# A third expert tile in step 20, routing ahead of the expert work in every step, and two adding scatters moved into the tail

## The chip, the cores and the metric

One core of a Trainium2 chip runs the kernel. Times are device microseconds of one execution; a kernel's time is the median of its runs. The profile is that of one execution.

## The reference

The input x has 3125 rows of 256 f32 values, and there are 50,000 edges, sorted by target, each with a weight. Two layers follow one another, each with a residual:

```python
x = x + gnn(layernorm(x))      # agg + h @ w_own + bias, agg = sum over edges of weight * (h @ w_nbr)[src]
x = x + moe(layernorm(x))      # 8 experts, the best 2 of each row
# moe: logits = z @ Wr + br; top 2 of softmax, renormalised
#      xe = norm(z) * ln_g[e] + ln_b[e];  h = gelu(xe @ W1[e] + b1[e]);  y = h @ W2[e] + b2[e]
#      out = sum of the two weighted y
```

Each expert has 256 to 1024 to 256 columns. Every row thus goes through two experts, 6250 row visits in all.

## The kernel before, in words

The rows are cut into NT = 25 blocks of 128. The edges are cut into NG = 49 groups of 8 chunks of 128 edges; block t needs groups 2t and 2t+1. Each engine runs its own program written out by hand, in order, and the engines meet only in semaphores. 24 steps (i = 0 to 23) do block i of the first layer, route block i−1 to experts and, from step LEAD = 3 on, run two expert tiles. What is left when the steps end is called the tail here. Tiles are of 128 rows of one expert; DVE chooses them at run time.

In a step, by engine:

* **POOL** gathers the source rows of groups 2i and 2i+1 (`gathers`, L348: 16 indirect loads, one for each chunk, into `G`, which has three slots of a group each), scatters block i−2's normalised rows into expert buckets (`to_buckets`, L355, two indirect stores) and adds finished tiles into `out` (`add_rows`, L366, one indirect add for each tile, which waits for the add before it).
* **DVE** takes z of the block before (`zn_scale_of`, L639, whose last line writes nmr), routes it (`route`, L652: from the logits to the running counts `so_far`), adds a group's partial sums (`add_group`, L576), turns ranks into places (`places`, L686), chooses the next tiles (`next_tile`, L710), finishes a tile's rows (`rows_back`, L738, whose first line frees PE's output bank) and makes x1 and z of the block (`x1_and_z`, L624; L628 is x1's sum). Between these short dependent operations it puts `one_hot` (L505): the 128 by 128 matrix of a chunk. Its slot is that of the group three back, so that the first chunk of group g waits until PE has done group g−3.
* **PE** multiplies gathered rows with one-hots (`group`, L983 on, L996), transposes z (L1020), makes logits (L1029) and ranks (`ranks`, L1038, which waits for `so_far`), and runs a tile: `rows_t` (transpose), `layer1` (L1061, 32 matmuls), `layer2` (L1077). `products` closes a block.
* **ACT** copies z_t (L847), writes the normalised rows (`zn_of`) and the gate (`share`), scales a tile's rows (`scaled`) and does the gelu.
* **SP** loads a tile's expert weights and rows and stores x1.

PE's order in a step from 5 on is: first half of group 2i; transpose of z; second half; logits; rows_t, layer 2 of the tile before; ranks; layer 1; ...; group 2i+1; layer 2; products; layer 1 of the second tile. In steps 1 to 4 (`i < SOON`) logits stand between the halves of group 2i and ranks right behind the second. DVE's order from step 5 on is zn_scale_of, with the one-hots of group 2i+2 in it; add_group(2i); route, with those of group 2i+3; rows_back of the second tile of the step before; places; two next_tile; add_group(2i+1); rows_back; x1_and_z. In steps 1 to 4 route comes first, and no one-hots lie in it.

Of the kernel before, what the change touches and what calls it, by code (L numbers as in the profile page):

```python
# [7 lines left out]
I32 = mybir.dt.int32  # L8
# [15 lines left out]
def gnn_moe(nc, x, src_t, dst_t, wgt_t, w_nbr, w_own, bias, Wr, br, W1x, W2, out):  # L24
# [33 lines left out]
    EARLY = 2 * (NT + 1 - LEAD)  # L58
    FIRST = EARLY - 4
# [5 lines left out]
    NW, NX, NY = 3, 4, 4  # L65
    assert NG == 2 * NT - 1 and KD == 2 and NT == TG * NTG and WX == AT_B2 + D and NTG * TG * D <= NW * WX
    assert FRONT + N <= NROW and NROW + P <= BUCKET and EARLY <= SURE and MT > SURE

    def enough(a):

        return min(a // 2 + LEAD - 2, NT - 1)

    ctx = ExitStack()
    with ctx:
# [65 lines left out]
        y, y_idx = sb("y", NY * D), sb("y_idx", NY, I32)  # L140
# [43 lines left out]
        def tiles_of(i):  # L184

            return (2 * (i - LEAD), 2 * (i - LEAD) + 1) if i >= LEAD else (None, None)
# [4 lines left out]
        def _(sp):  # L191
# [56 lines left out]
            for i in range(NT - 1):  # L248
                if i >= 1:
                    store(i - 1)  # L250
                if i == 0:
                    sp.wait_ge(gathered[NQ - 1], 16 * Q)
                    for e in range(E // 2):
                        out_weights(e)
                    padding()
                elif i == 1:
                    for e in range(E // 2, E):
                        out_weights(e)
                a, b = tiles_of(i + 1)
                if a is not None:  # L260
                    weights(a)
                    weights(b)
                    tokens(a)
                    tokens(b)
# [24 lines left out]
        def _(pool):  # L289
# [76 lines left out]
            def add_rows(a):  # L366
                pool.wait_ge(m_y, a + 1)
                if a:
                    pool.wait_ge(m_sum, 16 * a)
                pool.wait_ge(x1_out, 16 * (enough(a) + 1))  # L370
                if a == 0:
                    pool.wait_ge(trash_out, 16)
                k = a % NY
                pool.indirect_dma_start(  # L374
                    out=out, out_offset=bass.IndirectOffsetOnAxis(ap=y_idx[:, k:k + 1], axis=0),
                    in_=y[:, k * D:(k + 1) * D], in_offset=None, compute_op=ALU.add).then_inc(m_sum, 16)

            for i in range(NT - 1):
                a = tiles_of(i - 1)[0]
                if i >= 2:  # L380
                    gathers(2 * i, slice(0, CG // 2))
                if i == 2:
                    gathers(2 * i, slice(CG // 2, CG))
                    to_buckets(0)
                elif i > 2:
                    to_buckets(i - 2)
                    gathers(2 * i, slice(CG // 2, CG))
                if a:
                    add_rows(a - 1)
                if i >= 1:  # L390
                    gathers(2 * i + 1)
                if a is not None:
                    add_rows(a)
# [3 lines left out]
            add_rows(FIRST - 3)  # L397
            to_buckets(NT - 2)
            add_rows(FIRST - 2)
            add_rows(FIRST - 1)  # L400
            to_buckets(NT - 1)
            for a in range(FIRST, SURE):
                add_rows(a)

            def adds_from(a):
                pool.wait_ge(tile_ready, a + 1)
                with pool.If(pool.value_load(tile_used[0:1, a:a + 1], min_val=0, max_val=1)):  # L407
                    add_rows(a)
                    if a + 1 < MT:
                        adds_from(a + 1)  # L410
                    pool.wait_ge(m_sum, 16 * a + 16)
                    pool.sem_inc(carried, 1)
# [5 lines left out]
        def _(dve):  # L418
# [319 lines left out]
            def rows_back(a):  # L738
                k, w = a % NY, a % NW
                at, back = y[:, k * D:(k + 1) * D], xe[:, a % NX * ROW:(a % NX + 1) * ROW]  # L740
                dve.wait_ge(m_o, a + 1)
                if a >= NY:
                    dve.wait_ge(m_sum, 16 * (a - NY + 1))
                dve.tensor_tensor(at, ps_o[:, 0, 0:D], wx[:, w * WX + AT_B2:(w + 1) * WX], ALU.add).then_inc(m_yb, 1)  # L744
                dve.tensor_copy(y_idx[:, k:k + 1], back[:, D:D + 1])
                dve.wait_ge(m_yb, a + 1)
                dve.tensor_scalar(at, at, back[:, D + 1:D + 2], is_new[:, a:a + 1], ALU.mult, ALU.mult).then_inc(m_y, 1)  # L747

            for i in range(NT - 1):
                a = tiles_of(i)[0]  # L750
                soon = i < SOON
                if soon:
                    if i >= 1:
                        route(i - 1, NG)
                        zn_scale_of(i - 1, NG)
                else:
                    zn_scale_of(i - 1, 2 * i + 2)
                    add_group(2 * i)
                    route(i - 1, 2 * i + 3)
                if a and not soon:  # L760
                    rows_back(a - 1)
                if i >= 1:
                    places(i - 1)
                if a and soon:
                    rows_back(a - 1)
                if soon:
                    add_group(2 * i)
                    for g in range(2 * i + 2 if i else 3, 2 * i + 4):
                        for k in range(CG):
                            one_hot(g, k)  # L770
                if i >= 1:
                    na, nb = tiles_of(i + 1)
                    if na is not None:
                        next_tile(na)
                        next_tile(nb)
                add_group(2 * i + 1)
                if a is not None:
                    rows_back(a)
                x1_and_z(i, with_bias(i))
# [30 lines left out]
        def _(act):  # L810
# [91 lines left out]
            for i in range(NT - 1):  # L902
                a, b = tiles_of(i)
# [5 lines left out]
                if a is not None:  # L909
                    scaled(a)  # L910
                if i >= SOON:
                    zn_of(i - 1)
                    share(i - 1)
                if a is not None:
# [4 lines left out]
                if a is not None:  # L919
                    scaled(b)  # L920
                    gelu(b)
# [26 lines left out]
        def _(pe):  # L948
# [132 lines left out]
            for i in range(NT - 1):  # L1081
                a, b = tiles_of(i)
# [3 lines left out]
                if 1 <= i < SOON:  # L1086
                    logits(i - 1)
                    group(2 * i, range(CG // 2, CG))
                else:
                    group(2 * i, range(CG // 2, CG))  # L1090
                    if i >= 1:
                        logits(i - 1)
                if 1 <= i < SOON:
                    ranks(i - 1)
                if a is not None:
                    rows_t(a)
                if a:
                    layer2(a - 1)
                if i >= SOON:
                    ranks(i - 1)  # L1100
                if a is not None:
                    layer1(a)
                if i >= 1:
                    own_transpose(i)
                if a is not None:
                    rows_t(b)
                group(2 * i + 1)
                if a is not None:
                    layer2(a)
                products(i, i)  # L1110
                if b is not None:
                    layer1(b)
# [79 lines left out]
```

## Time and profile before

| | before |
|---|---|
| median of 3 runs | 767.51 us (763.56 to 768.68) |
| the profiled execution | 765.21 us, span 763.4 us |
| PE, DVE, POOL, ACT busy | 673.9, 467.9, 520.1, 250.4 us |
| mean granted TensorE clock | 0.975 |
| tiles run (adding scatters) | 55 |

The span runs from the first instruction to the last; the rest of the execution's time lies around it. A busy time is a sum over the whole run and says nothing of where an engine waits. In a row, `L996` is a line of the kernel, and what stands in square brackets is idle time of the engine just ahead and what ended it.

### The profile page before, as it was taken

The page shows a single profiled execution, that of the slowest core. Times are in us where ns is not written, and L with a number is a line of the kernel's source. Part 1 is how long each engine was busy: PE and PEld are TensorE (multiplying, and loading weights), DVE is VectorE, ACT ScalarE, POOL GpSimd, SP SyncE. Part 2 cuts the span into 40 slices and gives each one's busy share as a digit, 9 for nine tenths or more (in the row PEclk, how much of TensorE's full clock was granted, in tenths as well). Part 3 has the DMA queues.
Part 4 walks back from the last instruction along what each step waited for, and adds up shares of the span by engine and source line. Part 5 has one row for each costly group of instructions (what it writes and reads, how often), then busy time and mean ns, then how long its engine had stood idle before and what let it go on. Part 6 is the DMA issues. An engine that isn't in the chain of part 4 may idle for free. (4 is left out here: it accounts for less than half of the span.)

```text
span 763.4 us, 15899 instructions
## 1 busy us (share of the span) xinstructions
PE 673.9 (88%) x4820; PEld 636.2 (83%) x4820; DVE 467.9 (61%) x2552; ACT 250.4 (33%) x756; POOL 520.1 (68%) x524
## 2 busy tenths in 40 slices
PE   0474699999999989999998999999899999999993
PEld 0473698899999989898897989989888998899993
DVE  7988756755685557557555754855665475776100
ACT  3841123233333232323223232322323233344341
POOL 7677777777777777777777777777777775322211
PEclk9998889999999999999999999999999999999997
DMA  9899865776667666756766675676667566576641
GB/s 290 292 339 324 305 216 141 226 243 199 205 183 245 204 176 210 242 166 179 245 205 175 210 241 163 182 246 203 182 205 241 162 179 222 142 214 212 179 146 17
DMA packets 59080, 159.47 MB, mean 209 GB/s; under 512 B 10928, under 2 KB 36784, under 8 KB 50928
## 3 DMA queue, kind: packets, MB, share of 16 engines
q1 hardware_dynamic: 29856, 93.17, 35.6%
q0 software_dynamic: 29136, 65.23, 31.9%
q8 instruction: 43, 0.70, 0.4%
q14 instruction: 45, 0.37, 0.1%
HBM read 136.80 MB, written 21.56 MB: 207 GB/s over the span
## 5 line engine op out<-in xcount | busy, mean ns | idle before, releaser
L318 POOL DMA_INDIRECT G<-tab,idx x368 | 354.7, 964 | 114.0 <-issue 110.6
L883 ACT ACTIVATE hid_t<-ps_h,wx 128x128 f32<-128x128 f32 x440 | 125.8, 368 | 341.6 <-PE ps_h L1061 341.6
L996 PE MATMUL ps_agg<-S,G 128*128 128x128 f32 x1568 | 200.2, 286 | 32.3 <-DMA G<-tab,idx 28.7
L996 PEld LDWEIGHTS ps_agg<-S,G 128*128 128x128 f32 x1568 | 191.4, 201 | 37.3 <-DMA G<-tab,idx 33.3
L1061 PE MATMUL ps_h<-xe_t,wx 128*128 128x128 f32 x1760 | 209.7, 278 | 3.0 <-ACT xe_t L871 3.0
L1061 PEld LDWEIGHTS ps_h<-xe_t,wx 128*128 128x128 f32 x1760 | 206.0, 194 | 5.2 <-issue 3.5
L1077 PE MATMUL ps_o<-w_sb,hid_t 128*128 x880 | 199.4, 380 | 0.8 <-issue 0.8
L1077 PEld LDWEIGHTS ps_o<-w_sb,hid_t 128*128 128x128 f32 x880 | 163.2, 190 | 21.4 <-issue 1.5
L374 POOL DMA_INDIRECT out<-y,y_idx x55 | 88.7, 1612 | 82.7 <-DVE y L747 66.3
L512 DVE TENSOR_SCALAR S<-iota_f,rel,wgt_sb 128x128 f32<-128x128 f32 x392 | 124.5, 358 | 0.0
L744 DVE TENSOR_TENSOR y<-ps_o,wx 128x256 f32<-128x256 f32 x55 | 23.4, 425 | 133.3 <-PE ps_o L1077 133.3
L589 DVE TENSOR_TENSOR agg<-agg,ps_agg 128x128 f32<-128x128 f32 x48 | 13.8, 287 | 95.7 <-PE ps_agg L996 95.7
L362 POOL DMA_INDIRECT buckets<-zrow,place_i x50 | 49.7, 994 | 29.6 <-DVE place_i L708 15.0
L871 ACT ACTIVATE xe_t<-ps_t,wx 128x128 f32<-128x128 f32 x110 | 45.1, 470 | 74.2 <-PE ps_t L1048 74.2
L612 DVE TENSOR_SCALAR root<-root,vs 128x1 f32<-128x1 f32 x150 | 40.7, 272 | 3.4
L854 ACT ACTIVATE zrow<-z,nmr,root 128x256 f32<-128x256 f32 x50 | 27.2, 594 | 15.3 <-DVE nmr L649 15.3
L1012 PE MATMUL ps_x<-wnbr_sb,agg 128*128 128x256 f32 x100 | 25.9, 381 | 6.3 <-DVE agg L592 6.3
L318 POOL DMA_INDIRECT G<-x,idx x24 | 23.4, 976 | 7.2 <-issue 7.2
L616 DVE SCALAR_TENSOR_TENSOR root<-root 128x1 f32<-128x1 f32 x150 | 24.5, 163 | 5.2
L1012 PEld LDWEIGHTS ps_x<-wnbr_sb,agg 128*128 128x128 f32 x100 | 18.8, 190 | 9.7 <-DVE agg L592 7.3
L958 PE MATMUL ps_z<-ident,xn_t 128*128 128x128 f32 x50 | 10.0, 282 | 19.0 <-ACT xn_t L834 19.0
L1008 PE MATMUL ps_x<-wown_sb,own_t 128*128 128x256 f32 x100 | 25.7, 379 | 0.0
(118 smaller groups left out, 572.3 us busy)
## 6 DMA issues: line engine op xcount, KB each, us to landing
wx<-W1x SPq DMA_DIRECT2D x55, 1158.0 KB, 6.4
w_sb<-W SPq DMA_DIRECT2D x8, 1024.0 KB, 16.4
xe<-buckets SPq DMA_DIRECT2D x55, 129.0 KB
G<-tab,idx POOLq DMA_INDIRECT x368
xs<-x SPq DMA_DIRECT2D x5, 640.0 KB, 10.0
tab<-wx SPq DMA_DIRECT2D x5, 640.0 KB, 7.6
out<-xs SPq DMA_DIRECT2D x25, 128.0 KB
buckets<-pad SPq DMA_DIRECT2D x8, 129.0 KB, 17.5
```

The source lines that it names most:

```text
L318: pool.indirect_dma_start(out=to, out_offset=None, in_=rows, in_offset=bass.IndirectOffsetOnAxis(ap=at, axis=0)).then_inc(done, 16)
L362: pool.indirect_dma_start(out=buckets, out_offset=bass.IndirectOffsetOnAxis(ap=place_i[:, 2 * b + k:2 * b + k + 1], axis=0), in_=zrow[:, ( ...
L374: pool.indirect_dma_start(out=out, out_offset=bass.IndirectOffsetOnAxis(ap=y_idx[:, k:k + 1], axis=0), in_=y[:, k * D:(k + 1) * D], in_off ...
L512: last = dve.tensor_scalar(S[:, s * P:(s + 1) * P], iota_f[:, :], rel[:, c:c + 1], wgt_sb[:, c:c + 1], ALU.is_equal, ALU.mult)
L612: n = step(dve.tensor_scalar(r[:, 4:5], r[:, j + 1:j + 2], r[:, j + 1:j + 2], v[:, j + 1:j + 2], ALU.mult, ALU.mult))
L854: last = act.activation(zrow_v[:, t % 2, k, 0:D], z[:, :], ACT.Identity, bias=nmr[:, :], scale=root[:, 8 + 5:8 + 6])
L871: last = act.activation(xe_t[:, (k * KD + d) * P:(k * KD + d + 1) * P], ps_t[:, 0, d * P:(d + 1) * P], ACT.Identity, bias=wx[:, w * WX + A ...
L883: act.activation(hid_t[:, (k * KH + j) * P:(k * KH + j + 1) * P], ps_h[:, j // 4, j % 4 * P:(j % 4 + 1) * P], ACT.Gelu, bias=wx[:, w * WX ...
L996: last = pe.matmul(ps_agg[:, g % 2, d * P:(d + 1) * P], G[:, s * D + d * P:s * D + (d + 1) * P], S[:, s * P:(s + 1) * P], start=(k == 0 an ...
L1012: last = pe.matmul(ps_x[:, 0, 0:D], agg_v[:, t % 3, d, :], wnbr_sb[:, d * D:(d + 1) * D], start=False, stop=(d == KD - 1))
L1061: last = pe.matmul(ps_h[:, j // 4, j % 4 * P:(j % 4 + 1) * P], wx[:, at:at + P], xe_t[:, (k * KD + d) * P:(k * KD + d + 1) * P], start=(d ...
L1077: last = pe.matmul(ps_o[:, 0, 0:D], hid_t[:, (k * KH + j) * P:(k * KH + j + 1) * P], w2_sb[:, ds(e * (KH * D) + j * D, D)], start=(j == 0) ...
```

## The change

THIRD = 20: step 20 takes three tiles, 34 to 36, and each later tile number moves up one place in the steps, so that the tail begins with tile 43 and not 42. The third tile stands at the end of the step on PE and ACT, and the addition of tile 35 behind x1_and_z on DVE.

In all steps from 1 on PE now makes logits between the halves of group 2i and ranks right behind the second half. From step 5 on DVE does route right behind zn_scale_of, and add_group(2i) after it; places and the next_tile calls come ahead of rows_back of the last tile of the step before. ACT does zn_of and share ahead of scaled.

The scatters of tiles 36 and 38 (LATE) are left out of POOL's steps and done in the tail, in the order 40, 36, 41, 42, 38. Their rows wait in the first columns of `xs`, which the stored blocks 0 and 1 have left; `y_idx` has a column for each tile.

```diff
@@ -55,20 +55,34 @@
     NQ = SLOTS // Q
     LEAD = 3
     SOON = LEAD + 2
-    EARLY = 2 * (NT + 1 - LEAD)
-    FIRST = EARLY - 4
+    THIRD = NT - 5
+    FIRST = 2 * (NT - 1 - LEAD) + 1
+    EARLY = FIRST + 4
     SURE = -(-2 * N // P)
     LEFT = E * (P - 1)
     MT = EARLY + (LEFT + 2 * P + LEFT) // P
     TRASH = NROW
     PAD_AT = E * BUCKET
     NW, NX, NY = 3, 4, 4
+    LATE = [FIRST - 7, FIRST - 5]
+    TAIL = [FIRST - 3, LATE[0], FIRST - 2, FIRST - 1, LATE[1]]
+    ADDS = [a for a in range(FIRST - 3) if a not in LATE] + TAIL + list(range(FIRST, MT))
     assert NG == 2 * NT - 1 and KD == 2 and NT == TG * NTG and WX == AT_B2 + D and NTG * TG * D <= NW * WX
     assert FRONT + N <= NROW and NROW + P <= BUCKET and EARLY <= SURE and MT > SURE
+    def added(a):
+
+        return ADDS.index(a) + 1
+
+    def tiles_of(i):
+
+        if i < LEAD:
+            return []
+        return list(range(2 * (i - LEAD) + (i > THIRD), 2 * (i + 1 - LEAD) + (i >= THIRD)))
+
     def enough(a):
-        return min(a // 2 + LEAD - 2, NT - 1)
+        return min((a if a <= 2 * (THIRD - LEAD) + 1 else a - 1) // 2 + LEAD - 2, NT - 1)
     ctx = ExitStack()
     with ctx:
...
@@ -181,9 +195,11 @@
         x_v = x.rearrange("(g t p) d -> g p t d", g=NTG, p=P)
         xn_v = tab.rearrange("(g t p) d -> g p t d", g=NTG, p=P)
-        def tiles_of(i):
-
-            return (2 * (i - LEAD), 2 * (i - LEAD) + 1) if i >= LEAD else (None, None)
+        def outputs_of(a):
+
+            if a in LATE:
+                return xs[:, LATE.index(a) * D:(LATE.index(a) + 1) * D]
+            return y[:, a % NY * D:(a % NY + 1) * D]
         block = ctx.enter_context(nc.Block())
...
@@ -256,12 +272,13 @@
                 elif i == 1:
                     for e in range(E // 2, E):
                         out_weights(e)
-                a, b = tiles_of(i + 1)
-                if a is not None:
+                for a in tiles_of(i + 1)[0:2]:
                     weights(a)
-                    weights(b)
+                for a in tiles_of(i + 1)[0:2]:
                     tokens(a)
-                    tokens(b)
+                for a in tiles_of(i + 1)[2:]:
+                    weights(a)
+                    tokens(a)
             store(NT - 2)
             tokens(FIRST + 2)
...
@@ -365,18 +382,17 @@
             def add_rows(a):
                 pool.wait_ge(m_y, a + 1)
-                if a:
-                    pool.wait_ge(m_sum, 16 * a)
+                if added(a) > 1:
+                    pool.wait_ge(m_sum, 16 * (added(a) - 1))
                 pool.wait_ge(x1_out, 16 * (enough(a) + 1))
                 if a == 0:
                     pool.wait_ge(trash_out, 16)
-                k = a % NY
                 pool.indirect_dma_start(
-                    out=out, out_offset=bass.IndirectOffsetOnAxis(ap=y_idx[:, k:k + 1], axis=0),
-                    in_=y[:, k * D:(k + 1) * D], in_offset=None, compute_op=ALU.add).then_inc(m_sum, 16)
+                    out=out, out_offset=bass.IndirectOffsetOnAxis(ap=y_idx[:, a:a + 1], axis=0),
+                    in_=outputs_of(a), in_offset=None, compute_op=ALU.add).then_inc(m_sum, 16)
             for i in range(NT - 1):
-                a = tiles_of(i - 1)[0]
+                adds = tiles_of(i - 2)[1:]
                 if i >= 2:
                     gathers(2 * i, slice(0, CG // 2))
                 if i == 2:
@@ -384,22 +400,27 @@
                     to_buckets(0)
                 elif i > 2:
                     to_buckets(i - 2)
+                    for a in adds[:-1]:
+                        add_rows(a)
                     gathers(2 * i, slice(CG // 2, CG))
-                if a:
-                    add_rows(a - 1)
+                for a in adds[-1:]:
+                    if a not in LATE:
+                        add_rows(a)
                 if i >= 1:
                     gathers(2 * i + 1)
-                if a is not None:
-                    add_rows(a)
+                for a in tiles_of(i - 1)[0:1]:
+                    if a not in LATE:
+                        add_rows(a)
             gathers(NG - 1, slice(0, CG // 2))
             to_buckets(NT - 3)
             gathers(NG - 1, slice(CG // 2, CG))
-            add_rows(FIRST - 3)
+            for a in TAIL[0:2]:
+                add_rows(a)
             to_buckets(NT - 2)
-            add_rows(FIRST - 2)
-            add_rows(FIRST - 1)
+            for a in TAIL[2:]:
+                add_rows(a)
             to_buckets(NT - 1)
-            for a in range(FIRST, SURE):
+            for a in ADDS[ADDS.index(FIRST):SURE]:
                 add_rows(a)
             def adds_from(a):
...
@@ -736,18 +757,20 @@
                 after(m)
             def rows_back(a):
-                k, w = a % NY, a % NW
-                at, back = y[:, k * D:(k + 1) * D], xe[:, a % NX * ROW:(a % NX + 1) * ROW]
+                w = a % NW
+                at, back = outputs_of(a), xe[:, a % NX * ROW:(a % NX + 1) * ROW]
                 dve.wait_ge(m_o, a + 1)
-                if a >= NY:
-                    dve.wait_ge(m_sum, 16 * (a - NY + 1))
+                if a in LATE:
+                    dve.wait_ge(x1_out, 16 * (LATE.index(a) + 1))
+                elif a >= NY and a - NY not in LATE:
+                    dve.wait_ge(m_sum, 16 * added(a - NY))
                 dve.tensor_tensor(at, ps_o[:, 0, 0:D], wx[:, w * WX + AT_B2:(w + 1) * WX], ALU.add).then_inc(m_yb, 1)
-                dve.tensor_copy(y_idx[:, k:k + 1], back[:, D:D + 1])
+                dve.tensor_copy(y_idx[:, a:a + 1], back[:, D:D + 1])
                 dve.wait_ge(m_yb, a + 1)
                 dve.tensor_scalar(at, at, back[:, D + 1:D + 2], is_new[:, a:a + 1], ALU.mult, ALU.mult).then_inc(m_y, 1)
             for i in range(NT - 1):
-                a = tiles_of(i)[0]
+                now = tiles_of(i)
                 soon = i < SOON
                 if soon:
                     if i >= 1:
@@ -755,28 +778,25 @@
                         zn_scale_of(i - 1, NG)
                 else:
                     zn_scale_of(i - 1, 2 * i + 2)
+                    route(i - 1, 2 * i + 3)
                     add_group(2 * i)
-                    route(i - 1, 2 * i + 3)
-                if a and not soon:
-                    rows_back(a - 1)
                 if i >= 1:
                     places(i - 1)
-                if a and soon:
-                    rows_back(a - 1)
+                    for a in tiles_of(i + 1):
+                        next_tile(a)
+                for a in tiles_of(i - 1)[-1:]:
+                    rows_back(a)
                 if soon:
                     add_group(2 * i)
                     for g in range(2 * i + 2 if i else 3, 2 * i + 4):
                         for k in range(CG):
                             one_hot(g, k)
-                if i >= 1:
-                    na, nb = tiles_of(i + 1)
-                    if na is not None:
-                        next_tile(na)
-                        next_tile(nb)
                 add_group(2 * i + 1)
-                if a is not None:
+                if now:
+                    rows_back(now[0])
+                x1_and_z(i, with_bias(i))
+                for a in now[1:-1]:
                     rows_back(a)
-                x1_and_z(i, with_bias(i))
             zn_scale_of(NT - 2, NG)
             route(NT - 2, NG)
@@ -900,25 +920,24 @@
             act.activation(th[:, :], eps_sb[:, :], ACT.Gelu)
             own_rows(1)
             for i in range(NT - 1):
-                a, b = tiles_of(i)
+                now = tiles_of(i)
                 if i >= 1:
                     z_copy(i - 1)
                 if 1 <= i < SOON:
                     share(i - 1)
                     zn_of(i - 1)
-                if a is not None:
-                    scaled(a)
-                if i >= SOON:
+                elif i >= SOON:
                     zn_of(i - 1)
                     share(i - 1)
-                if a is not None:
+                for a in now[0:1]:
+                    scaled(a)
                     gelu(a)
                 if i >= 1:
                     own_copy(i)
                     own_rows(i + 1)
-                if a is not None:
-                    scaled(b)
-                    gelu(b)
+                for a in now[1:]:
+                    scaled(a)
+                    gelu(a)
             z_copy(NT - 2)
             own_copy(NT - 1)
             zn_of(NT - 2)
@@ -1079,37 +1098,35 @@
                 last.then_inc(m_o, 1)
             for i in range(NT - 1):
-                a, b = tiles_of(i)
+                now, before = tiles_of(i), tiles_of(i - 1)
                 group(2 * i, range(CG // 2))
                 if i >= 1:
                     z_transpose(i - 1)
-                if 1 <= i < SOON:
+                if i >= 1:
                     logits(i - 1)
-                    group(2 * i, range(CG // 2, CG))
-                else:
-                    group(2 * i, range(CG // 2, CG))
-                    if i >= 1:
-                        logits(i - 1)
-                if 1 <= i < SOON:
+                group(2 * i, range(CG // 2, CG))
+                if i >= 1:
                     ranks(i - 1)
-                if a is not None:
-                    rows_t(a)
-                if a:
-                    layer2(a - 1)
-                if i >= SOON:
-                    ranks(i - 1)
-                if a is not None:
-                    layer1(a)
+                if now:
+                    rows_t(now[0])
+                if before:
+                    layer2(before[-1])
+                if now:
+                    layer1(now[0])
                 if i >= 1:
                     own_transpose(i)
-                if a is not None:
-                    rows_t(b)
+                if now:
+                    rows_t(now[1])
                 group(2 * i + 1)
-                if a is not None:
-                    layer2(a)
+                if now:
+                    layer2(now[0])
                 products(i, i)
-                if b is not None:
-                    layer1(b)
+                if now:
+                    layer1(now[1])
+                for a in now[2:]:
+                    rows_t(a)
+                    layer2(a - 1)
+                    layer1(a)
             z_transpose(NT - 2)
             logits(NT - 2)
             own_transpose(NT - 1)
```

## Rows read from the trace of the kernel before

**Rows 1.** The profile's busy times: engine, busy us, share of the span, instructions

```profile
PE 673.9 (88%) x4820; PEld 636.2 (83%) x4820; DVE 467.9 (61%) x2552; ACT 250.4 (33%) x756; POOL 520.1 (68%) x524
```

**Rows 2.** Waits: engine, line, releaser, us in total, times, longest

```profile
POOL out L374 <- DVE y L747: 66.3, 15, 5.7
PE ps_agg L996 <- DMA G<-tab,idx: 28.7, 17, 5.4
PE ps_x L1038 <- DVE so_far L681: 0.7, 1, 0.7
```

**Rows 3.** Timeline, POOL, two neighbouring steps: start, us, what, idle ahead

```profile
453.75 1.64 POOL L374 DMA_INDIRECT out<-y,y_idx  x1 [0.30 <-issue]
...
480.47 1.62 POOL L374 DMA_INDIRECT out<-y,y_idx  x1 [0.30 <-issue]
```

**Rows 4.** Timeline, DVE, x1's sum in steps 4, 6, 7, 22 and 23

```profile
136.62 0.42 DVE L628 TENSOR_TENSOR xs<-xs,ps_x 128x256 f32<-128x256 f32 x1 [0.59 <-PE ps_x L1012]
...
187.79 0.42 DVE L628 TENSOR_TENSOR xs<-xs,ps_x 128x256 f32<-128x256 f32 x1 [0.59 <-PE ps_x L1012]
...
212.44 0.42 DVE L628 TENSOR_TENSOR xs<-xs,ps_x 128x256 f32<-128x256 f32 x1 [0.59 <-PE ps_x L1012]
...
612.73 0.42 DVE L628 TENSOR_TENSOR xs<-xs,ps_x 128x256 f32<-128x256 f32 x1 [0.59 <-PE ps_x L1012]
...
638.36 0.42 DVE L628 TENSOR_TENSOR xs<-xs,ps_x 128x256 f32<-128x256 f32 x1 [0.59 <-PE ps_x L1012]
```

**Rows 5.** Timeline, PE, around the second half of group 2i, steps 17 and 18

```profile
457.95 3.13 PE L996 MATMUL ps_agg<-S,G 128*128 128x128 f32 x16 [1.90 <-DMA G<-tab,idx]
...
462.05 3.65 PE L1077 MATMUL ps_o<-w_sb,hid_t 128*128 x16
...
482.32 1.95 PE L996 MATMUL ps_agg<-S,G 128*128 128x128 f32 x16
484.10 0.38 PE L1020 MATMUL ps_z<-ident,z 128*128 128x128 f32 x2
484.69 2.05 PE L996 MATMUL ps_agg<-S,G 128*128 128x128 f32 x16 [0.20 <-DMA G<-tab,idx]
486.58 0.51 PE L1029 MATMUL ps_x<-wr_sb,z_t 128*128 128x8 f32 x4
486.94 0.42 PE L1048 MATMUL ps_t<-ident,xe 128*128 128x128 f32 x2
487.20 3.62 PE L1077 MATMUL ps_o<-w_sb,hid_t 128*128 x16
```

**Rows 6.** Timeline, PE, step 4, where logits stand between the halves

```profile
115.73 0.38 PE L1020 MATMUL ps_z<-ident,z 128*128 128x128 f32 x2
...
117.05 2.03 PE L996 MATMUL ps_agg<-S,G 128*128 128x128 f32 x16
```

**Rows 7.** Timeline, DVE, from z to so_far around step 18

```profile
482.23 0.41 DVE L637 TENSOR_SCALAR z<-xs,mv,root 128x256 f32<-128x256 f32 x1
...
486.83 0.15 DVE L649 SCALAR_TENSOR_TENSOR nmr<-mv,root 128x1 f32<-128x1 f32 x1
...
487.37 0.33 DVE L512 TENSOR_SCALAR S<-iota_f,rel,wgt_sb 128x128 f32<-128x128 f32 x1
...
489.41 0.15 DVE L681 TENSOR_TENSOR so_far<-so_far,both 128x8 f32<-128x8 f32 x1
```

**Rows 8.** Timeline, PE, layer 1 of two neighbouring tiles of the tail

```profile
708.18 3.73 PE L1061 MATMUL ps_h<-xe_t,wx 128*128 128x128 f32 x32
...
715.42 3.73 PE L1061 MATMUL ps_h<-xe_t,wx 128*128 128x128 f32 x32
```

**Rows 9.** Stretches behind gather waits: us, busy by engine, granted clock, DMA share, GB/s

```profile
270.82:272.82 2.00, 2.00 (x10) 2.00 (x11) 0.23 (x2) 0.00 (x0) 1.66 (x2) 0.53 0.43 112
405.80:407.80 2.00, 2.00 (x18) 2.00 (x18) 0.00 (x0) 0.00 (x0) 1.64 (x2) 1.00 0.39 114
591.65:593.65 2.00, 2.00 (x10) 2.00 (x11) 0.48 (x3) 0.00 (x0) 1.51 (x2) 0.54 0.35 98
```

More of the change, by code:

```diff
@@ L139, in gnn_moe @@
         xe, xe_t = sb("xe", NX * ROW), sb("xe_t", 2 * KD * P)
-        y, y_idx = sb("y", NY * D), sb("y_idx", NY, I32)
+        y, y_idx = sb("y", NY * D), sb("y_idx", MT, I32)
         ps_agg = bank("ps_agg", 2)
@@ L410, in adds_from @@
                         adds_from(a + 1)
-                    pool.wait_ge(m_sum, 16 * a + 16)
+                    pool.wait_ge(m_sum, 16 * added(a))
                     pool.sem_inc(carried, 1)
```

## The prediction

> **What bounds the kernel now.** I read the shares first: PE is busy 88% of the span [rows 1], but that is an average over a start, 24 steps and a tail. So I went to the waits [rows 2], and then to the timelines of single engines for one step. The chain of waits reaches back only into the tail, where it follows one adding scatter after another; it says nothing of the steps.
>
> In the steps POOL sets the pace. In its timeline each instruction follows the last after 0.30 us of issue and waits for nothing, and the same scatter of two neighbouring steps stands 480.47 − 453.75 = 26.72 us apart [rows 3]: 16 gathers, 2 bucket writes, 2 adds. The x1 sums on DVE show what a step lasts [rows 4]: 24.65 us where PE is still behind POOL (187.79 to 212.44: its pure work), but (612.73 − 212.44) / 15 = 26.69 from there on. PE therefore has 26.7 − 24.65 = 2.0 us of slack a step, and spends it waiting for gathers, ahead of the second half of group 2i (0.20 and 1.90 us in the two steps shown, 28.7 in all) [rows 2, 5]. In the tail it is the other way round: POOL waits for DVE's y [rows 2], and one tile takes 715.42 − 708.18 = 7.24 us of PE [rows 8].
>
> So the change is to be judged by one question: what does the new order cost PE in each of the steps 5 to 22, against 2.0 us of slack?
>
> **The change part by part.**
>
> *The third tile.* 7.24 us of PE work [rows 8] go into step 20 and leave the tail: 0 if PE is the bound in both places, a gain up to the gather waits of the steps after 20 if POOL is. Replaying the rule of next_tile on the routing that the reference computes gives 55 tiles in the old order (as many as the profile counts) and 55 in the new one, though tile 36 then holds 111 rows and not 128; no tile is added. On SP, tile 36's weights wait for the addition of tile 33 early in step 20, and hold behind them its token load and the store of block 19, which no one needs before the scatters of tile 36 and later: 0.
>
> *Two scatters.* Tiles 36 and 38 are added in the tail. Ahead of the last gathers POOL saves one add (39 becomes a scatter ahead of them): 1.62 + 0.30 us [rows 3], which counts only where POOL is the bound. In the tail POOL waits 66.3 us for y in 15 waits [rows 2], and the two take their places in these: 0; if that cover were gone, each costs up to a tile's 7.24.
>
> *Logits between the halves of group 2i.* Logits need ACT's copy of z_t. Steps 1 to 4 already have this order: from z's transpose to the second half 117.05 − 115.73 = 1.32 us [rows 6]. Where the logits come later the transpose takes 0.22 (I take it and the logits' 0.36 from the starts in rows 5: 484.10 to 484.69 less the 0.20 of waiting and a restart; 486.58 to 486.94). So 1.32 − 0.58 = 0.74 us of PE idle a step. Ends: 0 (if a gather is late anyway) and 0.85.
>
> *Ranks ahead of the expert work: the large term.* Ranks need so_far, the last operation of DVE's route. Today ranks stand behind a tile's layer 2, some 3.6 us [rows 5] that cover it, and the wait is 0.7 us once in the whole run [rows 2]. The change takes that cover away: behind the second half nothing is left for PE but ranks, and all expert work is queued behind them. And route cannot end sooner than group 2i does. Its first one-hot builds the slot of group 2i+3, which three-slot rotation makes the slot of group 2i; it waits until PE has done that group. From this one-hot to the end of so_far it is 489.41 + 0.15 − 487.37 = 2.19 us [rows 7]. In the step shown the group ends at 484.69 + 2.05 = 486.74, with 0.05 for each hand-over so_far would end at 488.98 and ranks start at 489.03; PE is free at 486.58, where its next matmul starts [rows 5]. **Stall 2.45 us.** The other input of route, nmr, comes 486.83 − 482.64 = 4.19 us after z [rows 7]; with add_group and the route behind it so_far now ends 489.56 − 482.64 = 6.9 us after z, while the chain over the group will end 484.10 + 1.32 + 2.05 + 0.05 + 2.19 − 482.64 = 7.1 us after z: the group is the later. Ends: 2.19 (the one-hots alone) and 489.56 − 486.58 = 2.98, what ranks would wait in the step shown if DVE kept its old order.
>
> *On DVE* add_group(2i), places and two next_tile now stand ahead of the addition of the last step's second tile. PE needs that addition only before the next layer 2, behind a layer 1 (3.73) [rows 8] and a whole group (twice 1.78 by rows 5): 0. ACT scales the tile behind zn and the gate, both done before ranks are; layer 2 covers it: 0.
>
> *The sum.* A step of 24.65 + 0.74 + 2.45 = 27.8 us is above POOL's 26.7, so POOL no longer sets the pace and its gather waits go. Eighteen such steps take 500.4 us; they took 612.73 − 136.62 = 476.1 [rows 4]: **+24.3**. In step 23 no group 2i+3 is left, so route has no one-hots and waits for no group; its stall lies between 0 and 2.45, I take half: 24.65 + 0.74 + 1.2 = 26.6 us against 638.36 − 612.73 = 25.6 [rows 4]: +1.0.
>
> *The clock.* Idle gaps can put PE's clock down. Eight gather waits of the steps are 1.7 us or longer; behind three of them the granted clock was near 0.5, the 1.2 GHz level (0.53 and 0.54 behind the first and the last of the three); behind five it stayed at 1.00, as at 405.80 [rows 9]. A fallen step costs (462.05 − 457.95) − (487.20 − 484.69) = 1.6 us from second half to layer 2 [rows 5]. The new stall is as long as those waits, so I take their share: 3/8 of 18 steps, times 1.6: **+10.8**. Ends: 0, and 18 × 1.6 = +28.8.
>
> The Trainium skill (TensorE: Matmul & The Clock Gate, "HAM oscillation — how this bites in real kernels") tells of matmul bursts that a wait cuts in every round, with the throttle back in every round; by that the sum would take the upper end, about 819 us. This trace has shown it in three of eight only.
>
> Profiled execution 765.2 (its span 763.4, 1.8 around it) + 24.3 + 1.0 + 10.8 = **801 us**. That execution lies 2.3 below the median of the runs, 767.5.
>
> **The rivals.**
> *The clock falls in every step*: 765.2 + 25.3 + 28.8 = 819. For it: a stall in each step, with the logits' 0.74 just before it; against it: the five waits with the clock at 1.00.
> *The stalls are mostly hidden*, ranks' at its low end of 2.19 and logits' at 0: 24.65 + 2.19 = 26.84 a step, 18 × 26.84 − 476.1 = +7, and 1 for step 23: 773, up to 785 with fallen clocks.
> *POOL's pace holds* (the other side). If logits and ranks together cost PE less than the 2.0 us of slack, steps stay at 26.7, PE waits where it used to wait for gathers, and the third tile fills the waits of steps 21 and 22. It is decided there, at 2.0 us a step. Price: the tile fills two gather waits of 28.7 / 17 = 1.7 us [rows 2] and spares one fallen clock of 1.6, 5 us together: 760. For it: PE now waits at almost the same place. Against it: the 2.19 alone is above 2.0, and it starts only when the group ends, however late its gathers come.
> *The third tile is one too many* (a tile more in all): 7.24 more; the replay speaks against it.
>
> **How the numbers follow.** Forecast (stalls in every step, clock in some): 0.64, from 790 to 813. Clock in every step: 0.13. Stalls mostly hidden: 0.12. POOL's pace: 0.10. A tile more: 0.01. The range leaves out POOL's pace, and the lowest of the hidden case: 779 to 820. Under 1% a measurement of this kernel can't be told from no change (7.7 us around 767.5). POOL's pace at 760 lies just inside that line (759.8), so its 0.10 goes to both sides: faster 0.04, same 0.07 with the bottom of the hidden case; slower 0.89.
>
> **What would show it.** Right: the x1 sums of steps 5 to 22 stand 27.8 us apart, more where the clock fell, and 7.2 more over step 20; ranks' first matmul waits for so_far about 18 times 2.4 us, some 44 in all; logits wait for z_t; the gather waits of PE are almost gone, and POOL waits inside the steps; granted clock below 0.97. From the last x1 sum to the end it is 7 us shorter. Wrong: steps of 26.7 with gather waits left, or ranks starting right behind the group, which would mean that the one-hot did not wait for it.

## The result, and the profile after

The changed kernel takes 821.84 us (820.64 to 822.47, 4 runs), the kernel before 767.38 on the same chip: 1.0717 times as long, 95% interval 1.0677 to 1.0757. Its profiled execution takes 820.64 us, its span is 819.0, its mean granted clock 0.958. The forecast was 801 us, from 779 to 820: right in sign, and below the measurement by 20.8 us.

The waits of the changed kernel (engine, line, releaser, us in total, times, longest) show where PE now stands idle:

```profile
POOL buckets L379 <- DVE place_i L729: 74.3, 20, 11.1
PE ps_x L1057 <- DVE so_far L702: 42.6, 20, 2.4
PE ps_x L1048 <- ACT z_t L867: 13.0, 25, 1.3
DVE S L533 <- PE ps_agg L1015: 11.1, 18, 1.7
PE ps_agg L1015 <- DMA G<-tab,idx: 5.8, 2, 5.4
```

L1057 is ranks' first matmul (L1038 before). It waited 0.7 us once and waits 42.6 us now, while the gather waits fell from 28.7 to 5.8 [rows 2]. The two gather waits that are left lie ahead of step 5, as did 6.4 us of the 28.7, so that in the steps from 5 on 22.3 us fell to nothing; the prediction counted all 28.7 there. The one-hot (L533) waits 18 times for the group, and POOL waits in the steps for places that come late: POOL no longer sets the pace.

PE's timeline in steps 7 and 8 (start, us, what, idle ahead):

```profile
207.90 0.40 PE L1057 MATMUL ps_x<-so_far,ones 128*128 128x16 f32 x2 [2.30 <-DVE so_far L702]
208.14 0.37 PE L1058 MATMUL ps_x<-both,lower 128*128 128x8 f32 x2
208.36 0.42 PE L1067 MATMUL ps_t<-ident,xe 128*128 128x128 f32 x2
208.92 3.72 PE L1096 MATMUL ps_o<-w_sb,hid_t 128*128 x16
212.47 3.73 PE L1080 MATMUL ps_h<-xe_t,wx 128*128 128x128 f32 x32
...
230.59 0.38 PE L1039 MATMUL ps_z<-ident,z 128*128 128x128 f32 x2
231.44 0.61 PE L1048 MATMUL ps_x<-wr_sb,z_t 128*128 128x8 f32 x4 [0.47 <-ACT z_t L867]
231.91 2.03 PE L1015 MATMUL ps_agg<-S,G 128*128 128x128 f32 x16
236.25 0.40 PE L1057 MATMUL ps_x<-so_far,ones 128*128 128x16 f32 x2 [2.30 <-DVE so_far L702]
236.49 0.37 PE L1058 MATMUL ps_x<-both,lower 128*128 128x8 f32 x2
236.71 0.42 PE L1067 MATMUL ps_t<-ident,xe 128*128 128x128 f32 x2
237.26 3.12 PE L1096 MATMUL ps_o<-w_sb,hid_t 128*128 x7
239.74 2.92 PE L1096 MATMUL ps_o<-w_sb,hid_t 128*128 x10
242.50 3.73 PE L1080 MATMUL ps_h<-xe_t,wx 128*128 128x128 f32 x32
```

In step 8 it is 1.32 us from z's transpose to the second half, as foreseen [rows 6], and from there to ranks 4.34: 1.89 of work and the 2.45 of the forecast [rows 5]. Two things were not foreseen. From ranks to layer 2 it is 1.02 us in step 7 (207.90 to 208.92), where the sum had 0.62: 0.36 for ranks and 0.25 for the row transposes. And layer 2 takes 3.55 us in step 7 and 5.24 in step 8. The granted clock tells the two steps apart: it is 1.00 (2.4 GHz) in the one and 0.50 (1.2 GHz) in the other (us, PE busy, granted clock, DMA share, GB/s of two stretches behind ranks):

```profile
209.90:211.90 2.00, 2.00 (x11) 1.00 0.21 70
238.25:240.25 2.00, 2.00 (x6) 0.50 0.18 66
```

On DVE in step 8, route's first one-hot waits for the group, and so_far ends 2.06 + 0.15 = 2.21 us behind its start, where the forecast had 2.19 [rows 7]:

```profile
233.31 0.15 DVE L670 SCALAR_TENSOR_TENSOR nmr<-mv,root 128x1 f32<-128x1 f32 x1
233.38 0.15 DVE L679 TENSOR_TENSOR lg<-ps_x,br_sb 128x8 f32<-128x8 f32 x1
233.98 0.35 DVE L533 TENSOR_SCALAR S<-iota_f,rel,wgt_sb 128x128 f32<-128x128 f32 x1 [0.45 <-PE ps_agg L1015]
...
236.04 0.15 DVE L702 TENSOR_TENSOR so_far<-so_far,both 128x8 f32<-128x8 f32 x1
```

The x1 sums (steps 4, 7, 8, 19, 20, 21, 22, 23), which answer to rows 4:

```profile
137.16 0.42 DVE L649 TENSOR_TENSOR xs<-xs,ps_x 128x256 f32<-128x256 f32 x1 [0.59 <-PE ps_x L1031]
...
225.50 0.42 DVE L649 TENSOR_TENSOR xs<-xs,ps_x 128x256 f32<-128x256 f32 x1 [0.59 <-PE ps_x L1031]
...
255.54 0.42 DVE L649 TENSOR_TENSOR xs<-xs,ps_x 128x256 f32<-128x256 f32 x1 [0.59 <-PE ps_x L1031]
...
579.01 0.42 DVE L649 TENSOR_TENSOR xs<-xs,ps_x 128x256 f32<-128x256 f32 x1 [0.59 <-PE ps_x L1031]
...
607.32 0.42 DVE L649 TENSOR_TENSOR xs<-xs,ps_x 128x256 f32<-128x256 f32 x1 [0.57 <-PE ps_x L1031]
...
644.57 0.42 DVE L649 TENSOR_TENSOR xs<-xs,ps_x 128x256 f32<-128x256 f32 x1 [0.59 <-PE ps_x L1031]
...
674.57 0.42 DVE L649 TENSOR_TENSOR xs<-xs,ps_x 128x256 f32<-128x256 f32 x1 [0.59 <-PE ps_x L1031]
...
701.32 0.42 DVE L649 TENSOR_TENSOR xs<-xs,ps_x 128x256 f32<-128x256 f32 x1 [0.59 <-PE ps_x L1031]
```

A step takes about 28.3 us where the clock held (579.01 to 607.32) and 30.0 where it fell (644.57 to 674.57; 225.50 to 255.54); it fell in 12 of the steps 5 to 22. The 37.25 us between the sums of steps 20 and 21 hold the third tile (7.25). The span grew by 55.6 us: 61.3 from step 4's sum to step 22's (537.4 against 476.1), of which 7.25 are the third tile; 1.1 in step 23; 0.5 ahead of step 4; and −7.4 in the tail (117.7 against 125.0), which has a tile less.

### The profile page after: what moved, and what is told of

Read it like the earlier page. It is cut to its first block and busy times, and to the rows that moved or that the text cites. A ratio compares the mean times of both kernels' runs of the same rounds, so it can differ in the third digit from the quotient of the medians.

```text
span 819.0 us, 15892 instructions
## 1 busy us (share of the span) xinstructions
PE 700.4 (86%) x4820; PEld 648.3 (79%) x4820; DVE 468.4 (57%) x2564; ACT 254.6 (31%) x756; POOL 518.0 (63%) x524
## 5 line engine op out<-in xcount | busy, mean ns | idle before, releaser
L1096 PE MATMUL ps_o<-w_sb,hid_t 128*128 x880 | 221.2, 409 | 2.4 <-issue 0.4
L1015 PE MATMUL ps_agg<-S,G 128*128 128x128 f32 x1568 | 195.8, 282 | 9.2 <-DMA G<-tab,idx 5.8
L1096 PEld LDWEIGHTS ps_o<-w_sb,hid_t 128*128 128x128 f32 x880 | 177.0, 206 | 33.3 <-issue 7.3
L1015 PEld LDWEIGHTS ps_agg<-S,G 128*128 128x128 f32 x1568 | 187.8, 198 | 10.3 <-DMA G<-tab,idx 6.5
L390 POOL DMA_INDIRECT out<-y,y_idx x53 | 85.4, 1612 | 76.3 <-DVE y L770 48.0
L533 DVE TENSOR_SCALAR S<-iota_f,rel,wgt_sb 128x128 f32<-128x128 f32 x392 | 123.6, 361 | 11.1 <-PE ps_agg L1015 11.1
L1057 PE MATMUL ps_x<-so_far,ones 128*128 128x16 f32 x50 | 9.5, 266 | 42.6 <-DVE so_far L702 42.6
L1057 PEld LDWEIGHTS ps_x<-so_far,ones 128*128 128x128 f32 x50 | 7.8, 194 | 46.4 <-DVE so_far L702 46.4
L1048 PEld LDWEIGHTS ps_x<-wr_sb,z_t 128*128 128x128 f32 x100 | 13.4, 195 | 19.0 <-ACT z_t L867 19.0
```

The costliest lines, as they stand in the source:

```text
L390: pool.indirect_dma_start(out=out, out_offset=bass.IndirectOffsetOnAxis(ap=y_idx[:, a:a + 1], axis=0), in_=outputs_of(a), in_offset=None, ...
L533: last = dve.tensor_scalar(S[:, s * P:(s + 1) * P], iota_f[:, :], rel[:, c:c + 1], wgt_sb[:, c:c + 1], ALU.is_equal, ALU.mult)
L1015: last = pe.matmul(ps_agg[:, g % 2, d * P:(d + 1) * P], G[:, s * D + d * P:s * D + (d + 1) * P], S[:, s * P:(s + 1) * P], start=(k == 0 an ...
L1096: last = pe.matmul(ps_o[:, 0, 0:D], hid_t[:, (k * KH + j) * P:(k * KH + j + 1) * P], w2_sb[:, ds(e * (KH * D) + j * D, D)], start=(j == 0) ...
```

## The experiments

The theory under test is the *cover* theory: the change took away the work that covered PE's wait for `so_far`. By it the loss is PE's stall at ranks in steps 5 to 22, with the fallen clock and the slow restart behind it; third tile and scatters are worth nothing while PE sets the pace. Dots in a diff stand for lines left out. Ratios stand against the kernel before on the same chip.

**The new order alone** (no third tile, no late scatters):

```diff
-    THIRD = NT - 5
-    FIRST = 2 * (NT - 1 - LEAD) + 1
+    THIRD = 2 * NT
+    FIRST = 2 * (NT - 1 - LEAD)
...
-    LATE = [FIRST - 7, FIRST - 5]
-    TAIL = [FIRST - 3, LATE[0], FIRST - 2, FIRST - 1, LATE[1]]
+    LATE = []
+    TAIL = [FIRST - 3, FIRST - 2, FIRST - 1]
...
```

> The kernel before with the new order of routing alone, on PE, DVE and ACT: no third tile (THIRD beyond the last step) and no late scatters. Cover theory (the loss is PE's stall at ranks in steps 5 to 22, with what the clock does behind it; third tile and scatters are worth nothing while PE sets the pace): 18 stalls of 2.3 us, steps of 28.35 us or 30.05 us, 822 us, between 816 and 828. Rival theory (the third tile, with its weights, its scatters and its place on DVE, is a good part of the loss): 795 us or less.

Measured: 820.49 us, ratio 1.0716 (1.0682 to 1.0751). The order alone gives the whole loss; ranks wait 42.9 us for so_far, and the clock fell in 12 of the steps 5 to 22 here too. The third tile as a cause falls.

**The third tile and the scatters alone** (the old order of PE, DVE and ACT from step 5 on):

```diff
 # PE; DVE and ACT likewise as before
...
-                if i >= 1:
+                if 1 <= i < SOON:
                     logits(i - 1)
                 group(2 * i, range(CG // 2, CG))
-                if i >= 1:
+                if i >= SOON:
+                    logits(i - 1)
+                if 1 <= i < SOON:
                     ranks(i - 1)
...
                     layer2(before[-1])
+                if i >= SOON:
+                    ranks(i - 1)
```

> The changed kernel with the old order of routing on PE, DVE and ACT: third tile in step 20 and two late scatters stay. Cover theory: POOL sets the pace again, steps of 26.7 us, and the tile fills PE's gather waits behind step 20: 760 us, between 756 and 766. Rival theory (third tile): 785 us or more.

Measured: 759.95 us, ratio 0.993 (0.990 to 0.996), a gain. Its x1 sums of steps 20 to 23:

```profile
556.63 0.42 DVE L649 TENSOR_TENSOR xs<-xs,ps_x 128x256 f32<-128x256 f32 x1 [0.59 <-PE ps_x L1036]
590.05 0.42 DVE L649 TENSOR_TENSOR xs<-xs,ps_x 128x256 f32<-128x256 f32 x1 [0.40 <-PE ps_x L1036]
614.70 0.42 DVE L649 TENSOR_TENSOR xs<-xs,ps_x 128x256 f32<-128x256 f32 x1 [0.38 <-PE ps_x L1036]
639.34 0.42 DVE L649 TENSOR_TENSOR xs<-xs,ps_x 128x256 f32<-128x256 f32 x1 [0.59 <-PE ps_x L1036]
```

Behind the third tile PE runs its pure 24.65 us a step, since POOL has got ahead of it meanwhile. Step 23's sum stands at 639.34, only 1.0 later than before [rows 4], though one tile more, of 7.24 us, has been done by then.

**Ranks alone put back** (the changed kernel; from step 5 on ranks stand behind layer 2, logits stay between the halves, DVE and ACT keep the new order):

```diff
                 group(2 * i, range(CG // 2, CG))
-                if i >= 1:
+                if 1 <= i < SOON:
                     ranks(i - 1)
...
                     layer2(before[-1])
+                if i >= SOON:
+                    ranks(i - 1)
```

> The changed kernel with one edit: from step 5 on ranks stand behind layer 2 of the tile before again. Cover theory: so_far is long there when PE comes to ranks, the stall is gone, logits' 0.74 us fit into POOL's slack, PE's step is 25.5 us and POOL's pace of 26.7 rules: 761 us, between 756 and 768. Rival (the loss is in DVE's and ACT's new order, that is in rows_back behind the tile choice and scaled behind the gate, or in logits between the halves): above 785 us.

Measured: 762.13 us, ratio 0.9955 (0.9928 to 0.9981). One edit takes back the whole loss; ranks wait 0.4 us once. Rows_back behind the tile choice, scaled behind the gate and logits between the halves cost nothing that shows in the time, as long as POOL sets the pace. Behind the third tile, where PE does, logits' price is there: the x1 sums of steps 22 and 23 stand 25.43 us apart, against the 24.64 of the run before.

```profile
615.28 0.42 DVE L649 TENSOR_TENSOR xs<-xs,ps_x 128x256 f32<-128x256 f32 x1 [0.59 <-PE ps_x L1031]
640.71 0.42 DVE L649 TENSOR_TENSOR xs<-xs,ps_x 128x256 f32<-128x256 f32 x1 [0.58 <-PE ps_x L1031]
```

**Route without one-hots**:

```diff
-                    route(i - 1, 2 * i + 3)
+                    route(i - 1, NG)
                     add_group(2 * i)
+                    for k in range(CG):
+                        one_hot(2 * i + 3, k)
```

> The changed kernel with route free of one-hots from step 5 on; the eight of group 2i+3 come behind add_group(2i). Cover theory with the one-hot's wait as the cause of most of the stall: so_far is then 5.8 us behind z, by nmr, PE comes 4.7 behind z, and the stall falls from 2.30 to about 0.7 to 1.1 us as in step 23; a step of 26.7 to 27.0, few fallen clocks: 770 to 785 us. Rival (the place of ranks costs PE its cover however short route is): stalls of 2 us stay and the time is above 805.

Measured: 773.39 us, ratio 1.0101 (1.0073 to 1.0129). A step of its PE timeline:

```profile
277.38 2.03 PE L1017 MATMUL ps_agg<-S,G 128*128 128x128 f32 x16
280.18 0.40 PE L1059 MATMUL ps_x<-so_far,ones 128*128 128x16 f32 x2 [0.77 <-DVE so_far L702]
```

The stall falls from 2.30 to 0.77 us; most steps take 26.8 us, and the clock falls in none of 5 to 22. The one-hots, with the wait of the first, were 1.5 us of each stall. The wait by itself is the smaller part, about 0.55 us a step by the waits of the changed kernel (11.1 us in 18, less one of 1.7), an estimate; the rest is the time that DVE spends on one-hots between route's operations. The other 0.8 us of the stall is left to zn_scale_of, which stands ahead of route on DVE and ends with nmr; the prediction calls nmr an input of route, but route does not read it; it only comes behind it in DVE's program. The run with route first bears this out.

**The stall filled with work** (PE repeats a tile's row transposes ten times ahead of ranks; the copies write the same values):

```diff
...
+                if i >= SOON:
+                    rows_t(now[0], 10)
                 if i >= 1:
                     ranks(i - 1)
-                if now:
+                if now and i < SOON:
                     rows_t(now[0])
```

> The changed kernel with PE kept busy in its stall: from step 5 on the row transposes of the step's first tile come ahead of ranks and are done ten times over (20 matmuls of 0.11 us, 2.2 us; the last of them is the one that counts). The stall's length stays, its idleness goes. Clock theory (12 of 18 steps pay 1.7 us for a fallen clock behind the stall): no fall behind ranks, all steps between 27.7 and 28.3 us, 821 less 20 and less up to 5 for the transpose that is moved into the stall: 794 to 802 us. Rival (what those steps pay is not for the idle gap but comes with the late work itself): 812 us or more, steps of 30 us stay.

Measured: 800.31 us, ratio 1.0445 (1.0413 to 1.0476). PE in one step, and the x1 sums of two:

```profile
256.05 2.03 PE L1015 MATMUL ps_agg<-S,G 128*128 128x128 f32 x16
257.91 2.35 PE L1067 MATMUL ps_t<-ident,xe 128*128 128x128 f32 x20
260.38 0.40 PE L1057 MATMUL ps_x<-so_far,ones 128*128 128x16 f32 x2
```

```profile
249.64 0.42 DVE L649 TENSOR_TENSOR xs<-xs,ps_x 128x256 f32<-128x256 f32 x1 [0.59 <-PE ps_x L1031]
277.82 0.42 DVE L649 TENSOR_TENSOR xs<-xs,ps_x 128x256 f32<-128x256 f32 x1 [0.59 <-PE ps_x L1031]
```

Each step takes 28.2 us (277.82 − 249.64; 35.5 with the third tile) and the clock falls in none of 5 to 22. Ranks start 4.33 us behind the start of the second half (256.05 to 260.38), where it was 4.34: they come as late as ever, and only the idleness is gone. The gain is some 21 us (ratio 1.0445 against 1.0717). A step with the clock up is 0.1 us shorter than in the changed kernel, 2 us in all; the rest are the falls. So the 30.0 us steps of the changed kernel were the clock's, and the clock fell for the idle gap and not for the late work.

**The expert number loaded early** (PE's register load for layer 2, with its wait for the tile's choice, put into the stall):

```diff
...
+                e = expert_of(before[-1]) if before and i >= SOON else None
                 if i >= 1:
                     ranks(i - 1)
...
-                    layer2(before[-1])
+                    layer2(before[-1], e)
```

> The changed kernel with PE's register load of tile_e for the first layer 2 of a step put ahead of ranks, that is into the stall, from step 5 on. Theory on the 0.4 us a step that the forecast lacked (ranks to layer 2 is 1.02 us where the sum had 0.62): the load is shown as soon as PE's queue has run dry; with the load in the stall the gap falls to about 0.7 and the run by 18 times 0.3: 815 to 818 us, steps of 28.05 and 29.75. Rival (the 0.4 is the price of any restart after a stall): 821 to 823 us, the gap stays at 1.0.

Measured: 806.05 us, ratio 1.0515 (1.0485 to 1.0545), below what either theory gave. Around ranks in step 8:

```profile
233.78 0.40 PE L1057 MATMUL ps_x<-so_far,ones 128*128 128x16 f32 x2 [2.30 <-DVE so_far L702]
234.02 0.37 PE L1058 MATMUL ps_x<-both,lower 128*128 128x8 f32 x2
234.25 0.42 PE L1067 MATMUL ps_t<-ident,xe 128*128 128x128 f32 x2
234.50 3.62 PE L1100 MATMUL ps_o<-w_sb,hid_t 128*128 x16
```

From ranks to layer 2 it is 0.72 us and no longer 1.02, and steps take 27.95 or 29.65 us, 0.4 less: the load was most of the slow restart (18 times 0.4 = 7 us). The traces have the load itself. The first line is of step 7 of the changed kernel, the second of step 7 of the kernel before, the third of step 8 of this run (count; shortest, median and longest in ns; first and last start in us):

```profile
L1089 PEldq TENSOR_LOAD <-tile_e x1: 303/303/303, 208.0 to 208.0; - x1
L1070 PEldq TENSOR_LOAD <-tile_e x1: 302/302/302, 193.9 to 193.9; - x1
L1088 PEldq TENSOR_LOAD <-tile_e x1: 303/303/303, 229.2 to 229.2; - x1
```

In the kernel before it starts 1.6 us ahead of layer 2 (195.50), under matmuls. In the changed kernel it stands behind ranks in PE's program and starts only with them, 0.1 us behind 207.90; layer 2 follows 0.9 us behind it. In this run it is done before the stall begins. The rest of the gain is that the clock fell in 7 of the 18 steps and not in 12 (5 times 1.7 = 8.5 us), with the same 2.30 us of idleness in each. That was not foreseen.

**Route first**, as in steps 1 to 4:

```diff
+                    route(i - 1, NG)
                     zn_scale_of(i - 1, 2 * i + 2)
-                    route(i - 1, 2 * i + 3)
                     add_group(2 * i)
+                    for k in range(CG):
+                        one_hot(2 * i + 3, k)
...
```

(and `scaled` ahead of the gate and zn on ACT)

> The changed kernel with the order of steps 1 to 4 carried through for DVE too: route first, without one-hots, then zn_scale_of, add_group(2i), then the one-hots of group 2i+3; ACT scales the tile's rows ahead of the gate and zn. so_far then ends 1.5 us behind the logits, and the second half of the group, 1.8 us, covers it. Cover theory: no stall at ranks, logits' 0.74 and the restart stay, PE's step 25.5 to 26, POOL's pace 26.7 rules and the tile fills the waits behind step 20: 756 to 766 us. Rival (ranks ahead of the expert work cost something of themselves): above 775.

Measured: 763.41 us, ratio 0.9962 (0.9938 to 0.9987). The stall is gone with ranks still ahead of the expert work; in step 10 they start right behind the second half:

```profile
272.51 2.03 PE L1018 MATMUL ps_agg<-S,G 128*128 128x128 f32 x16
274.38 0.29 PE L1060 MATMUL ps_x<-so_far,ones 128*128 128x16 f32 x2
275.26 3.72 PE L1099 MATMUL ps_o<-w_sb,hid_t 128*128 x16
```

**The third tile without the late scatters** (the run of the third tile and the scatters, with these in POOL's steps):

```diff
-    LATE = [FIRST - 7, FIRST - 5]
-    TAIL = [FIRST - 3, LATE[0], FIRST - 2, FIRST - 1, LATE[1]]
+    LATE = []
+    TAIL = [FIRST - 3, FIRST - 2, FIRST - 1]
...
```

> Run e2_third_and_scatters without the two late scatters: every tile's add in its place in POOL's steps. If the gain of that run over the kernel before is the tile's (it fills PE's gather waits behind step 20): the same time, 758 to 763 us. If the scatters give it by taking 1.9 us each from POOL's steps: 763 to 767.

Measured: 760.75 us, ratio 0.9946 (0.9901 to 0.999). The tile gives a gain over the kernel before without the late scatters; what these add lies within the two intervals and was not told apart.

## Why the prediction was wrong in size

* **What bounds** (POOL's pace, 2.0 us of slack for PE): held. With the order put back the third tile gives 0.993, near the 760 us that the forecast had worked out for POOL's pace.
* **Third tile and scatters at 0**: held. The order alone costs what the whole change costs, and the tile's 7.25 us reappear over step 20 and are missing in the tail. 55 tiles ran, as the replay said.
* **Logits 0.74, ranks 2.45**: held to 0.1 us, with the chain that the forecast named: group, first one-hot, so_far (18 such waits; the stall falls to 0.77 without the one-hots).
* **The sum of a step, 27.8 us**: this step failed, as two terms are missing. The measured step with the clock up is 28.3. From ranks to layer 2 it is 1.02 us where the sum had 0.62: PE's load of the expert number, which runs under matmuls in the kernel before, comes behind ranks' wait now, and the expert-number run took 0.4 us a step off by moving it. The second half costs 0.1 more behind a wait than in the pure step, where it takes 1.78 us (193.10 to 194.88 in step 7 before); the forecast took 1.89 for it, from a half that stood behind a wait of 0.20 [rows 5]. Over 18 steps that is 9 us. Step 4 of the kernel before has the same order and shows the first of the two; the forecast took only the logits' price from it:

```profile
118.92 0.29 PE L1038 MATMUL ps_x<-so_far,ones 128*128 128x16 f32 x2
119.90 3.72 PE L1077 MATMUL ps_o<-w_sb,hid_t 128*128 x16 [0.20 <-issue]
```

It is 0.98 us from ranks to layer 2 there, and 0.88 in step 10 of the route-first run, though PE does not wait for so_far in either. So the load can show without a stall, when so_far comes just ahead of PE.

* **The clock, 3/8 of 18 steps times 1.6 us**: failed in the share. The price was right (1.7), but the clock fell in 12 of 18 steps: 20.4 us and not 10.8. The eight gather waits of before were no measure for a stall that returns in every step. That the logits' idle gap just ahead raises the share was not tested by a run of its own. The kept traces fit it: of gather waits of about 1.4 us or longer in the steps, 8 of 24 brought the clock down where no logits' gap stands ahead (the kernel before and the two runs of the third tile in the old order), and 4 of 5 where one does (the ranks-back and the route-first run). These are few. The Trainium skill (TensorE: Matmul & The Clock Gate, "HAM oscillation — how this bites in real kernels") tells of a throttle in every round for waits of about 3 to 5 us; the stall here is 2.30 us, a difference that the prediction passed over, and the clock fell in two rounds of three.
* 9 and 9.6 us are the 19 that the steps are longer than forecast, but for 0.7: the forecast rounded 27.84 to 27.8 before it took it 18 times. The remaining 2 us are no step of the forecast: the profiled execution of the changed kernel lies 1.2 us below its median, the part ahead of step 4 took 0.5 longer, and 801.3 was rounded to 801.
* The rival *clock in every step* came out near in time (819) by two errors that balance: it had all 18 falls and no slow restart.

What decides in which steps the clock falls was not settled: the same 2.30 us gave 12 falls in the changed kernel, 12 with the order alone and 7 with the early load.

## What to carry to other kernels

Before an instruction is moved ahead, ask which work stood between it and its input; that work was the cover, and on an engine with 2 us of slack a step, 3 us of new idleness turn the bound over. Look in the producer's code for operations put in to fill its gaps: here the one-hots, harmless while the consumer came late, lengthened the route and tied it to the very group that the consumer had just finished. Price a recurring stall with what follows it, the slow restart and the clock, and take the clock's share between none and all of the rounds rather than from a few stalls of another kind; and test parts alone, for the third tile in this slower change was by itself a gain of about 0.5%.

## What was not expected of the hardware

* A register load of PE takes 0.30 us. It costs nothing that shows where it starts 1.6 us ahead of its matmul, under others (193.9 and 195.50 in the kernel before). Behind an instruction that waits it starts only with that one, and its matmul follows 0.9 us behind it: 1.02 against 0.72 us from ranks to layer 2, and 0.4 us a step.
* Idle gaps of 2.30 us that return every 28 to 30 us put the clock to its lower level (0.50) in 12 of 18 steps, in the changed kernel and again with the order alone, and in 7 of 18 when the steps were 0.4 us shorter; gaps of 0.75 to 1.21 us, in the run with route free of one-hots, did so in none, and it fell in none when the gap was filled with repeated transposes. One fall costs 1.7 us.
